# The diagonal part of y for two tiles in one go every second step, and y put together one step later

## The diff under test

The diagonal part (y_diag) is no longer computed in each step: in every step with odd tb it runs for tile ty = tb - 1, into bank_b, and for tb, into bank_d, one right behind the other, and in even steps not at all. The addition of the parts of y, the gating, the square, the split and the output weights' split belong to ty, one step later than before; the output projection takes tile tb - 2. TensorE's order becomes: diagonal parts (odd steps), transposes, all three chunk states (now all in bank_b), output projection, carried part, gate, hs. ScalarE makes x_dt first and only then copies the first chunk's state and makes x_dec; VectorE has the sum and gating of ty and the first tap of the convolution ahead of the carry. The buffers x_dt and y1 become two, hs and sg three; each sequence has one more step at its end.

```diff
-        sg = sb("sg", [P, 2, T])
+        sg = sb("sg", [P, 3, T])
...
-        y1 = sb("y1", [P, T])
+        y1 = sb("y1", [P, 2, T])
...
-        hs = sb("hs", [P, 2, T])
+        hs = sb("hs", [P, 3, T])
         m_t = sb("m_t", [P, 2, 2, NT, P])
-        x_dt = sb("x_dt", [P, NT, P])
+        x_dt = sb("x_dt", [P, 2, NT, P])
         x_dec = sb("x_dec", [P, NS, P])
...
-            for k in range(-2, NTILE + 1):
-                tiles = [Tile(b, k + d) if 0 <= k + d < NTILE else None for d in (4, 3, 2, 1, 0, -1)]
+            for k in range(-2, NTILE + 2):
+                tiles = [Tile(b, k + d) if 0 <= k + d < NTILE else None for d in (4, 3, 2, 1, 0, -1, -2)]
...
-                def step(tq, tp, ta, tx, tb, tc):
-                    if tb:
-                        done(act, "state_pe", tb.i, 2, 1)
-                        v.activation(state[:, 0, :], bank_c[:, 0:P], ACT.Copy).then_inc(s["state_first"], 1)
+                def step(tq, tp, ta, tx, tb, ty, tc):
                     if ta and ta.n >= 1:
                         done(act, "silu", ta.i - 1)
                         first_tap(ta)
-                    if tb:
-                        act.wait_ge(s[f"wo_in{tb.q}"], (tb.pair + 1) * 16)
-                        done(act, "out_pe", tb.i - 2)
-                        v.activation(wo_split[:, tb.q, 0], woraw[:, tb.q, :], ACT.Copy).then_inc(s["wo_hi"], 1)
                     if tx:
...
                         done(act, "tr_pe", tx.i)
+                        by_head(x_dt[:, tx.q], dt_tok, tx, NT).then_inc(s["x_dt_done"], 1)
...
+                    if tb:
+                        done(act, "state_pe", tb.i)
+                        v.activation(state[:, 0, :], bank_b[:, 0:P], ACT.Copy).then_inc(s["state_first"], 1)
+                    if tx:
+                        if tb:
+                            done(act, "state_pe", tb.i)
                         by_head(x_dec, decay, tx, NS).then_inc(s["x_dec_done"], 1)
...
+                    if ty:
+                        act.wait_ge(s[f"wo_in{ty.q}"], (ty.pair + 1) * 16)
+                        done(act, "out_pe", ty.i - 2)
+                        v.activation(wo_split[:, ty.q, 0], woraw[:, ty.q, :], ACT.Copy).then_inc(s["wo_hi"], 1)
+                        done(act, "y_gated", ty.i)
+                        v.activation(y_split[:, ty.q, 0], yg[:], ACT.Copy,
+                                     scale=par[:, ty.n, NORMW:NORMW + 1]).then_inc(s["y_hi"], 1)
                     if ta:
                         if ta.n < 2:
                             act.wait_ge(s["bc_g"], b * NG + (NG - 1 + ta.n))
                         else:
-                            done(act, "y_skip", ta.i - 2)
+                            done(act, "y_skip", ta.i - 3)
                         done(act, "conv", ta.i, 3)
-                        v.activation(hs[:, ta.q, :], u[:], ACT.Silu).then_inc(s["silu"], 1)
-                    if tb:
-                        done(act, "y_gated", tb.i)
-                        if tb.n == 0:
-                            gate_copy(ta)
-                        v.activation(y_split[:, tb.q, 0], yg[:], ACT.Copy,
-                                     scale=par[:, tb.n, NORMW:NORMW + 1]).then_inc(s["y_hi"], 1)
-                        done(act, "sq_acc", tb.i - 1)
-                        if tb.g == 0:
-                            done(act, "ssq_pe", tb.group - 1)
+                        v.activation(hs[:, ta.third, :], u[:], ACT.Silu).then_inc(s["silu"], 1)
+                        done(act, "gate_pe", ta.i)
+                        v.activation(sg[:, ta.third, :], bank_c[:], ACT.Silu).then_inc(s["sgate"], 1)
...
+                    if ty:
+                        done(act, "sq_acc", ty.i - 1)
+                        if ty.g == 0:
+                            done(act, "ssq_pe", ty.group - 1)
                             v.activation(sqacc[:], yg[:], ACT.Square).then_inc(s["y_sq"], 1)
                         else:
                             v.activation(sq[:], yg[:], ACT.Square).then_inc(s["y_sq"], 1)
...
-                    if ta and not (tb and tb.n == 0):
-                        gate_copy(ta)
...
+                def skip(tile, bank):
+                    done(dve, "ydiag_pe", tile.i)
+                    done(dve, "y_gated", tile.i - 2)
+                    v.scalar_tensor_tensor(out=y1[:, tile.q, :], in0=hs[:, tile.third, :],
+                                           scalar=par[:, tile.n, SKIP:SKIP + 1], in1=bank[:],
+                                           op0=ALU.mult, op1=ALU.add).then_inc(s["y_skip"], 1)
...
-                def step(tq, tp, ta, tx, tb, tc):
+                def step(tq, tp, ta, tx, tb, ty, tc):
...
+                    if tc and tc.g == 0 and tc.n:
+                        join_group(b, range(NT // 2, NT))
+                    if tb and tb.n % 2:
+                        skip(ty, bank_b)
+                        skip(tb, bank_d)
+                    if ty:
+                        done(dve, "y_off", ty.i)
+                        done(dve, "y_skip", ty.i)
+                        v.tensor_tensor(y1[:, ty.q, P:T], y1[:, ty.q, P:T], y2[:], ALU.add).then_inc(s["y_sum"], 1)
+                        done(dve, "y_sum", ty.i)
+                        done(dve, "sgate", ty.i)
+                        done(dve, "y_hi", ty.i - 1)
+                        done(dve, "y_sq", ty.i - 1)
+                        done(dve, "y_lo", ty.i - 1)
+                        v.tensor_tensor(yg[:], y1[:, ty.q, :], sg[:, ty.third, :], ALU.mult).then_inc(s["y_gated"], 1)
...
+                    if conv:
+                        tap(ta, 1)
                     if tb:
                         carry(tb, 1)
                         carry(tb, 2)
-                        if not tx:
-                            x_low(b + 1, 1)
-                    if tc and tc.g == 0 and tc.n:
-                        join_group(b, range(NT // 2, NT))
-                    if conv:
-                        tap(ta, 1)
-                    if tb:
-                        done(dve, "ydiag_pe", tb.i)
-                        done(dve, "y_gated", tb.i - 1)
-                        v.scalar_tensor_tensor(out=y1[:], in0=hs[:, tb.q, :],
-                                               scalar=par[:, tb.n, SKIP:SKIP + 1], in1=bank_d[:],
-                                               op0=ALU.mult, op1=ALU.add).then_inc(s["y_skip"], 1)
...
                     if conv:
                         tap(ta, 2)
-                    if tb:
-                        done(dve, "yoff_pe", tb.i)
-                        done(dve, "y_sum", tb.i - 1)
-                        dve.wait_ge(s[f"sdo_in{tb.q}"], (tb.pair + 1) * 32)
-                        v.tensor_tensor(y2[:], bank_b[:, P:T], sdo[:, tb.q, :], ALU.mult).then_inc(s["y_off"], 1)
-                    if conv:
                         tap(ta, 3)
-                    if tb:
-                        done(dve, "y_off", tb.i)
-                        done(dve, "y_skip", tb.i)
-                        v.tensor_tensor(y1[:, P:T], y1[:, P:T], y2[:], ALU.add).then_inc(s["y_sum"], 1)
-                        done(dve, "y_sum", tb.i)
-                        done(dve, "sgate", tb.i)
-                        done(dve, "y_hi", tb.i - 1)
-                        done(dve, "y_sq", tb.i - 1)
-                        done(dve, "y_lo", tb.i - 1)
-                        v.tensor_tensor(yg[:], y1[:], sg[:, tb.q, :], ALU.mult).then_inc(s["y_gated"], 1)
...
+                    if ty:
+                        done(dve, "y_hi", ty.i)
+                        v.scalar_tensor_tensor(out=y_split[:, ty.q, 1], in0=yg[:],
+                                               scalar=par[:, ty.n, NORMW:NORMW + 1],
+                                               in1=y_split[:, ty.q, 0].bitcast(F32),
+                                               op0=ALU.mult, op1=ALU.subtract).then_inc(s["y_lo"], 1)
...
                     if tx and tx.n >= 2:
                         mix(tx, 0)
                         mix(tx, 1)
-                    if conv:
-                        fall_off(ta, 0)
                     if tb:
-                        done(dve, "y_hi", tb.i)
-                        v.scalar_tensor_tensor(out=y_split[:, tb.q, 1], in0=yg[:],
-                                               scalar=par[:, tb.n, NORMW:NORMW + 1],
-                                               in1=y_split[:, tb.q, 0].bitcast(F32),
-                                               op0=ALU.mult, op1=ALU.subtract).then_inc(s["y_lo"], 1)
...
-                    if conv:
-                        fall_off(ta, 1)
+                        done(dve, "yoff_pe", tb.i)
+                        done(dve, "y_sum", tb.i - 1)
+                        dve.wait_ge(s[f"sdo_in{tb.q}"], (tb.pair + 1) * 32)
+                        v.tensor_tensor(y2[:], bank_b[:, P:T], sdo[:, tb.q, :], ALU.mult).then_inc(s["y_off"], 1)
...
+                    if conv:
+                        fall_off(ta, 0)
```

(160 more changed lines are left out.)

57 lines of the change are left out of this document (19 added, 38 removed).

## The computation

```python
G = einsum('bclhn,bcshn->bclsh', C, B)            # per group, per chunk
M = G * exp(segsum(A * dt))                        # decay inside a chunk
Y_diag = einsum('bclsh,bcshp->bclhp', M, X)        # X = hs * dt
states = einsum('bclhn,bclhp->bchpn', B * decay, X)  # what each chunk adds
prev = carried over the chunks with the chunk's decay
Y_off = einsum('bclhn,bchpn->bclhp', C, prev) * exp(A_cs)
y = Y_diag + Y_off + D * hs
xg = y * silu(gate)
out = (xg * rsqrt(mean(xg * xg over the group) + eps) * norm_weight) @ out_proj_w.T
```

## The kernel as it stood

| what | value |
| --- | --- |
| time, median of 3 runs | 1639.23 us (1638.81 to 1639.63) |
| profiled execution, its own time | 1638.6 us |
| its span | 1636.9 us |
| TensorE (PE) busy | 1622.0 us, 99% of the span |
| VectorE (DVE) busy | 1399.8 us, 86% |
| ScalarE (ACT) busy | 1095.7 us, 67% |
| GpSimd (POOL) busy | 690.1 us, 42% |
| granted TensorE clock | 1.0 |
| one step, first chunk-state product to the next | 402.15 to 413.31 us, 11.16 us |
| the same work at a group's end, start of carry to start of carry | 447.73 to 459.83 us, 12.10 us |
| two join instructions at a group's end, VectorE | 1.38 us |
| VectorE idle in the step before carry, for TensorE | 1.26 us |

### Profiler output for the unedited kernel

How to read it: one execution, slowest core, us unless ns; L and a number is a source line. 1 busy time by engine, 2 the same in 40 slices (tenths; PEclk the granted TensorE clock), 3 DMA queues, 4 the chain that set the end, 5 groups by cost and what they waited for, 6 DMA issues and landing times.

```text
span 1636.9 us, 29105 instructions
## 1 busy us (share of the span) xinstructions
PE 1622.0 (99%) x9728; PEld 1359.8 (83%) x9728; DVE 1399.8 (86%) x2383; ACT 1095.7 (67%) x2975; POOL 690.1 (42%) x431
## 2 busy tenths in 40 slices
PE   8999999999999999999999999999999999999999
PEld 6888888888888888888788888888888888888876
DVE  6888888889898888888878888889989888898886
ACT  6577666767667676666567767667666666677661
POOL 3254434444444344344334443444534444444340
PEclk9999999999999999999999999999999999999999
DMA  4455444444454444453125544544445444444321
GB/s 143 123 158 139 131 135 143 130 130 147 123 139 142 123 144 121 140 148 117 41 87 170 147 128 134 148 126 142 127 133 137 139 133 142 125 142 136 112 79 52
DMA packets 101556, 210.92 MB, mean 129 GB/s; under 512 B 13600, under 2 KB 30624, under 8 KB 101280
## 3 DMA queue, kind: packets, MB, share of 16 engines
q1 hardware_dynamic: 101408, 209.06, 43.6%
HBM read 205.87 MB, written 3.15 MB: 128 GB/s over the span
## 4 chain that ended last, share of the span: by engine, by line
PE 93%; DVE 4%; issue 1%; ACT 1%; POOL 1%; DMA 0%; SPq 0%; DVEq 0%; POOLq 0%; ACTq 0%
PE bank_a L982 22%; PE bank_c L982 21%; PE bank_d L1115 8%; PE acc L1139 7%; PE acc L1141 7%; PE acc L1140 7%; PE bank_b L1124 5%; PE bank_c L991 4%; PE bank_b L1103 3%; PE acc L982 3%; PE bank_c L1103 2%; PE bank_b L982 1%; PE bank_d L1149 1%; DVE fall L806 1%; PE bank_d L1086 0%
## 5 line engine op out<-in xcount | busy, mean ns | idle before, releaser
L370 POOL TENSOR_TENSOR wlo<-wraw,whi 128x1024 fp32r<-128x1024 f32 x128 | 306.7, 2396 | 767.0 <-PE bank_a L982 742.7
L806 DVE TENSOR_TENSOR_SCAN fall<-fade_row,ident 128x512 f32<-128x512 f32 x256 | 313.1, 1224 | 1.0 <-POOL m_t L343 1.0
L754 DVE SCALAR_TENSOR_TENSOR u<-bank_a,par,u 128x511 f32<-128x511 f32 (+2 forms) x384 | 285.1, 743 | 5.6 <-ACT u L531 5.4
L796 DVE SCALAR_TENSOR_TENSOR state<-state,chunk_decay,bank_b 128x64 f32<-128x64 f32 x512 | 120.9, 278 | 167.0 <-PE bank_b L1103 162.4
L545 ACT ACTIVATE x_dt<-bank_c,dt_tok 128x64 f32<-128x64 f32 x992 | 221.6, 380 | 0.0
L545 ACT ACTIVATE x_dec<-bank_c,decay 128x64 f32<-128x64 f32 x744 | 166.3, 323 | 71.5 <-PE bank_c L991 71.5
L982 PE MATMUL bank_a<-xhi,whi 128*128 128x512 f32 x544 | 213.4, 392 | 0.4 <-DVE u L754 0.4
L1139 PE MATMUL acc<-wo_split,y_split 128*128 128x512 f32 x512 | 212.0, 414 | 0.0
L982 PE MATMUL bank_a<-xhi,wlo 128*128 128x512 f32 x544 | 211.8, 389 | 0.0
L982 PE MATMUL bank_a<-xlo,whi 128*128 128x512 f32 x544 | 211.7, 389 | 0.0
L982 PE MATMUL bank_c<-xhi,whi 128*128 128x512 f32 x512 | 202.2, 395 | 0.0
(11 more groups left out here) (242 smaller groups left out, 3245.3 us busy)
## 6 DMA issues: line engine op xcount, KB each, us to landing
wraw<-in_wmain_dram SPq DMA_DIRECT2D x128, 512.0 KB, 4.3
fade_row<-fade_scratch SPq DMA_DIRECT2D x256, 256.0 KB, 4.3
woraw<-in_wo_dram SPq DMA_DIRECT2D x128, 256.0 KB, 3.2
sdo<-exp_acs_scratch SPq DMA_DIRECT2D x256, 96.0 KB, 4.2
wraw<-in_wbc_dram SPq DMA_DIRECT2D x16, 512.0 KB, 3.5
out_dram<-xacc SPq DMA_DIRECT2D x8, 256.0 KB, 2.0
xacc<-in_x_dram SPq DMA_DIRECT2D x4, 256.0 KB, 3.4
xacc<-in_x_dram SPq DMA_DIRECT2D x1, 1024.0 KB, 7.6
```

Source lines behind the costliest of these rows:

```text
L370: v.tensor_tensor(wlo[:, tp.q].rearrange("p a k c -> p (a k c)"), wraw[:, tp.q, :], whi[:, tp.q].rearrange("p a k c -> p (a k c)").bitcast ...
L754: v.scalar_tensor_tensor(out=u[:, lag:T], in0=bank_a[:, 0:T - lag], scalar=hp[:, TAP3 - lag:TAP3 - lag + 1], in1=u[:, lag:T], op0=ALU.mult ...
L806: v.tensor_tensor_scan(fall[:, i], fade_row[:, ta.q, i], ident4[:], 0.0, ALU.mult, ALU.add)\
```

## Forecast, written ahead of the run

TensorE, busy for 99% of the span, was taken to bound the kernel. The terms 20 - 4 - 6 - 5 - 2 were summed to about 3 to 5 us saved: 1635 us, range 1621 to 1652.

## On the chip

Change in run time: +11.4%.

The changed kernel takes 1825.28 us (median of 4 runs, 1823.88 to 1827.73) against 1639.15 us before (4 runs): a ratio of 1.114, 95% interval 1.112 to 1.115, 186 us slower. The profiled execution has a span of 1826.0 us.

The account below looks back on a forecast made before the run.

Parts of the forecast that it names:

- TensorE visits the half-width products of the diagonal part once in two steps instead of twice: TensorE's diagonal parts: one visit to half width in two steps instead of two saves 0.33 us in each of 62 pairs, 20 us.
- The output projection, now between other kinds of work: TensorE's order: the output projection's new place was estimated to cost 0.03 us a step, 4 us back.
- The carried part, TensorE's products from the carry, can start 3.9 us into an even step: Even steps: carry on a longer chain, done at 3.9 us, TensorE ready at about 3.9; 0.1 us lost each, 6 us.
- The end of a group of 8 tiles: Group ends: VectorE's joins, now ahead of the carry, should hold TensorE by 0.35 us more, 14 times, 5 us.
- The added step: Each sequence's end: one more step, claimed to cost 1 to 2 us.
- The strongest way to the other side: Even steps: ScalarE's and VectorE's chain to the carry 0.4 us longer than reckoned, plus VectorE's group-end backlog; about 1660 us.

## Looking back

### Why the prediction was wrong

The prediction was 1635 us, between 1621 and 1652; the measured time is 1825 us.

**The main cause.** The change moved VectorE's sum of the parts of y and the gating, which read both inputs from SBUF, to the start of the step, where GpSimd forms the low part of the weights, also from SBUF. The later of two such instructions waited for the earlier: in an even step, one without the diagonal part, the low part took 3.06 us in place of 2.37, as VectorE's scans still ran when it was issued, and the sum, issued behind it, took 2.68 us in place of 0.55; in some other steps the gating took 2.78 us in place of 0.69. The recurrence over the chunks (the carry) had been put behind the sum, so TensorE waited for it, 166 us in all. Where GpSimd's weights' low part and sum of squares were cut to 8 columns and nothing else was changed, the kernel took 1669.3 us, 156 of the 186 us less; with the low part alone cut, 1679.6 us; with both cut the kernel before took 1637.0 us in place of 1639.2. With the carry put ahead of the sum and all work kept the changed kernel took 1710.7 us, 115 us less.

The Trainium skill, SBUF — State Buffer, section "Who interferes with whom", says that a VectorE instruction with two SBUF inputs contends with a GpSimd instruction that reads SBUF, and that one with at most one SBUF input, outside the modes that use two ports, does not. By that rule the traces agree: the sum of y rose from 629 to 1378 ns in the mean, while the convolution's taps, which have one input in PSUM, stayed at 743 and 745 ns.

**Point by point.**

- TensorE visits the half-width products of the diagonal part once in two steps instead of twice, which saves 0.33 us a pair, 20 us: right in mechanism and size. With GpSimd's two instructions cut, the diagonal parts of two tiles ran from 463.12 to the transposes at 465.02, 1.90 us where the products need 1.72, two of them in 0.11 us; with the starts before and behind them the visit costs about the 0.33 us that was reckoned, once a pair.
- The output projection, now between other kinds of work, costs 0.03 us a step: too small. In the same kernel the gate's first two products start 0.31 us apart (413.02 and 413.33) where 0.23 is usual, 0.08 a step or 10 us in 124 steps, against 4.
- The carried part, TensorE's products from the carry, can start 3.9 us into an even step, 0.1 us lost: this is the step that failed. It reckoned ScalarE's chain and the carry with VectorE free, and left out what stands ahead of the carry on VectorE, the sum, the gating and a tap. At the lengths that they have before, they would have fitted: with GpSimd's two instructions cut the carried part started 3.91 us into a step. They did not have those lengths, for the prediction looked only at which instructions come in what order on one engine and not at what GpSimd does at that time. In the changed kernel the carried part started 6.04 us into such a step.
- What a stall costs TensorE was taken as the stall itself. The clock was left out: behind a wait of 2.17 us the granted clock was 0.66 over 5 us, and with two products added to each even step, to keep TensorE at work in the wait, the changed kernel took 1791.6 us, 34 us less.
- The end of a group of 8 tiles costs 0.35 us more: half of what it is. Without the meeting with GpSimd such a pair is 1.65 us longer than a usual one (23.89 against 22.24), before 0.94 us (23.26 against 22.32): 0.71 us, 14 times, 10 us.
- The added step costs 1 to 2 us for each sequence: far too small. With GpSimd's two instructions cut, the stretch between the sequences grew from 113.5 to 126.9 us, the start by 1.7 and the end by 6.9 us, 22 us in all. Of the 13.4 us between, TensorE waits 4.9 us for VectorE's product of the carried part, which has to leave bank_b before the diagonal part of the last but one tile can enter it, 2.6 us for the carry, and 1.4 us for the next sequence's low part of x; before, its waits there were 2.8 us in all, against 10.4. The rest was not split.

The 30 us that are left with those two instructions cut are thus about 22 us at the sequences' ends and 9 us in the pairs, where group ends and the steps with layer-norm instructions outweigh the 0.08 us that a usual pair gains. So even without the main cause this change would not have been faster. The strongest way to the other side was named as a longer chain and VectorE's backlog, 1660 us; the chain did become longer, but by instructions that grew, not by those that were counted.

### What to carry to other kernels

Before an instruction of VectorE with both inputs in SBUF is moved, look at what GpSimd runs at its new place: durations hold for a place in time, not for an instruction, and one that doubles costs time only where something on the path stands behind it (with the sum of squares kept and only the low part of the weights cut, the scans were 85 us longer in all than with both cut, and the kernel 10 us slower; the sums and gatings of the changed kernel were 115 us longer than before, and 146 us came back once the low part was cut). Keep what TensorE waits for, here a carry of 1 us, ahead of what can wait: here that order gave back 115 us. And count what an added pipeline stage costs where the pipeline drains, once per sequence, before setting it against a tenth of a microsecond per step.

### What the runs showed of the hardware

- Where an instruction of VectorE with two SBUF inputs and one of GpSimd that reads SBUF met, the later one waited for the earlier, and its record was longer, without an idle gap in front of it. The weights' low part on GpSimd was 2.37 us where VectorE read PSUM beside it, 2.36 to 2.38 us also where such a VectorE instruction came behind it, and 3.06 us where VectorE's scans still ran for 0.87 us when it was issued; the sum of y, issued while it ran, ended 0.41 us after it. Here such a wait stood in the busy time, not in the waits: VectorE looked 192 us busier for the same instructions.
- A wait of TensorE of about 2 us was enough for the lower clock in some steps and not in others, and its length does not tell which: in the changed kernel the gate's products fell to 0.43 us apart behind 2.17 us of idle (at 450 us) and behind 2.04 us (at 1488 us), and kept to 0.23 us behind 2.04 us (at 501 us) and behind 2.12 us (at 193 us). Of its pairs of steps 24 of 60 were longer than 25.9 us, against 2 with TensorE kept at work. Products added in the idle time, of no use to the result, made the kernel 34 us faster. The Trainium skill, TensorE: Matmul & The Clock Gate, section "Part 1: The HAM clock gate", says that the clock is set by how busy TensorE has recently been; the run with the added products agrees, with a granted clock of 0.993 against 0.97.
